# Norm weights inside the attention's turning product, and 16-bit integers in both quantisations

### Which function is being tuned?

```python
x = x + tanh(g_xattn[0]) * mlstm(layernorm(x), ctx, ctx, ifgate_w, ifgate_b, outnorm_w)
x = x + tanh(g_ffn[0]) * quantised_ffn(layernorm(x), W1, b1, W2, b2)
x = x + tanh(g_xattn[1]) * align(ctx, layernorm(x))        # dynamic time warping
x = x + tanh(g_ffn[1]) * experts(layernorm(x), ...)        # 8 experts

# mlstm, per head of 16 features (8 heads):
d_mat = exp(log_d - m)
s_mat = (q @ k.T) / 4 * d_mat
h = (s_mat @ v) / (max(|sum(s_mat)|, exp(-m)) + eps)
h = h * rsqrt(mean(h * h) + 1e-6) * (1 + outnorm_w)

# quantised_ffn: twice this, with gelu between
scale = (max(x) - min(x)) / 255                            # over the whole tensor
zp = clip(round(-min(x) / scale) - 128, -128, 127)
xq = clip(round(x / scale) + zp, -128, 127)
y = ((xq - zp) @ wq.T) * (scale * w_scale) + b
```

### Which lines change?

- **Turning product.** `tmat` (made by GpSimd: twice the identity's columns of the 17 used rows a head, then the same identity times the norm weights) is the moving operand of two float32 products of 132 columns in place of the two transposes. Bank 7 then holds each head's result and, beside it, the result times its weight. `keep` copies all 264 columns; `oall` has 16 slots instead of 32, so `keep` waits from b = 16 on for `x2_ready`. GpSimd and `late_norm` lose the product with `onw_b`. TensorE waits for `turn_made` before the loop.
- **List orders.** ScalarE does both exps and `keep_turned` before `keep`; `squares` and VectorE's `divisors` and `mean_squares` come one pass earlier; the statistics of half 0 move into the loop; the tail's list is reordered; TensorE turns B - 2 ahead of weighing B - 1; the product `ab2_b` moves ahead of the loop; the second root goes behind ScalarE's first normalisation.
- **Quantisation.** ScalarE scales and writes int16 (`xqi`, `hqi`, the same bytes as `xq`, `hq`); VectorE clips int16 and writes bf16, and signals TensorE itself. GpSimd's twelve conversions are gone. VectorE makes the first 512 columns of x alone. A gelu of one column (`gwarm`) stands ahead of the scaling. In the second layer `add2` and `x3_stats` run one block closer behind.

The diff, cut to its core:

```diff
+XCUTS = [(512, 1024), (1024, 2048), (2048, 3072), (3072, 4096)]
...
-        oall = Bm[:, 4352:8704].rearrange("p (b w) -> p b w", b=B)
+        oall = Bm[:, 4352:8576].rearrange("p (n w) -> p n w", n=16)
+        tmat = Bm[:, 10240:10504].rearrange("p (s c) -> p s c", s=2)
...
+        hqi = Bm[:, 0:8192].bitcast(I16).rearrange("p (c t) -> p c t", c=NC)
+        xqi = Bm[:, 8192:10240].bitcast(I16)
...
+        def kept(m):
+            return oall[:, 4 * (m % 4):4 * (m % 4) + 4, :].rearrange("p b (s w) -> p (b s) w", s=2)
+
         def heads(m):
-            return oall[:, 4 * m:4 * m + 4, :].rearrange("p b (h w) -> p (b h) w", h=NH)
+            return kept(m)[:, :, 0:4 * VW].rearrange("p n (j w) -> p n j w", j=4)
+
+        def gained(m):
+            return kept(m)[:, :, 4 * VW:4 * VW + 4 * DH].rearrange("p n (j w) -> p n j w", j=4)
+
+        def by_head(ap):
+            return ap.rearrange("p (n j w) -> p n j w", j=4, w=DH)
+
+        def spread_out(f):
+            return f.rearrange("p (n j) -> p n j", j=4).unsqueeze(3).to_broadcast([P, 8, 4, DH])
...
+            ident4 = identf[:].rearrange("p (j w) -> p j w", j=4)
+            for half in range(2):
+                pool.tensor_copy(tmat[:, half, 0:4 * VW].rearrange("p (j w) -> p j w", j=4), ident4[:, :, 0:VW])
             pool.wait_ge(S["gain_ready"], 1)
+            for half in range(2):
+                ins = pool.tensor_tensor(tmat[:, half, 4 * VW:4 * VW + 4 * DH].rearrange("p (j w) -> p j w", j=4), ident4[:, :, 0:DH],
+                                         onw_b[:, 64 * half:64 * half + 64].rearrange("p (j w) -> p j w", j=4), ALU.mult)
+            ins.then_inc(S["turn_made"], 1)
+            pool.wait_ge(S["turn_made"], 1)
...
             def normed(m):
-                t = osq[:, m % 2]
                 f = fin[:, 1, 32 * m:32 * m + 32]
-                chain(pool.tensor_tensor(t.rearrange("p (m w) -> p m w", w=DH), heads(m)[:, :, 0:DH], last(f, DH), ALU.mult), m, 3)
+                chain(pool.tensor_tensor(by_head(osq[:, m % 2]), gained(m), spread_out(f), ALU.mult), m, 3)
 
             def onto(m):
-                t4 = four(osq[:, m % 2])
-                chain(pool.tensor_tensor(t4, t4, rep(onw_b[:], 4), ALU.mult), m, 4)
-                pool.tensor_tensor(g4(xs, m), g4(xs, m), t4, ALU.add).then_inc(S["x2_ready"], 1)
+                pool.tensor_tensor(g4(xs, m), g4(xs, m), four(osq[:, m % 2]), ALU.add).then_inc(S["x2_ready"], 1)
...
-            for c in range(4):
-                w = slice(1024 * c, 1024 * c + 1024)
-                pool.wait_ge(S["x_cut"], c + 1)
-                pool.tensor_scalar(xq[:, w], xn_w1[:, w], 1.0, -MAGIC, ALU.mult, ALU.add).then_inc(S["xq_ready"], 1)
             pool.wait_ge(S["ln_done"], G4 + 4)
             pool.wait_ge(S["ln_half"], 1)
             pool.tensor_tensor(xs[:], xs[:], rep(ab2_b[:], B), ALU.add).then_inc(S["b2_added"], 1)
-
-            for nb in range(G4):
-                w = slice(512 * nb, 512 * nb + 512)
-                pool.wait_ge(S["h_cut"], nb + 1)
-                pool.tensor_scalar(hq[:, :, w], hid[:, :, w], 1.0, -MAGIC, ALU.mult, ALU.add).then_inc(S["hq_ready"], 1)
...
+                if b % 4 == 0 and b >= 16:
+                    act.wait_ge(S["x2_ready"], b // 4 - 3)
+                act.activation(oall[:, b % 16, :], bank(7, 0, 264), ACT.Copy).then_inc(S["o_kept"], 1)
...
             for b in range(B):
                 weights_exp(b, 0)
-                if b >= 2:
-                    keep(b - 2)
                 weights_exp(b, 1)
                 if b >= 1:
                     keep_turned(b - 1)
-                if b % 4 == 2 and b >= 6:
+                if b >= 2:
+                    keep(b - 2)
+                if b % 4 == 1 and b >= 5:
                     squares(b // 4 - 1)
...
             keep_turned(B - 1)
             keep(B - 1)
             squares(G4 - 1)
-            roots(G4 - 1)
             act.wait_ge(S["shift_ready"], 1)
             for b in range(16):
-                if b == 10:
+                if b == 1:
+                    roots(G4 - 1)
+                if b == 12:
                     ln(1, (1,))
                 ins = act.activation(xn[:, b, :], xs[:, b, :], ACT.Identity, scale=lnt[:, 7, b:b + 1], bias=lnt[:, 1, b:b + 1])
...
+            act.activation(gwarm, cst[:, 0:1], ACT.Gelu)
+
...
-                v = xn[:, 8 * c:8 * c + 8]
-                act.activation(v, v, ACT.Identity, scale=qs[:, 8:9], bias=cst[:, 2:3]).then_inc(S["x_scaled"], 1)
+                w = slice(*XCUTS[c])
+                act.activation(xqi[:, w], xn_w1[:, w], ACT.Copy, scale=qs[:, 8:9]).then_inc(S["x_scaled"], 1)
...
-                v = hid[:, :, 512 * nb:512 * nb + 512]
-                act.activation(v, v, ACT.Identity, scale=qs[:, 16:17], bias=cst[:, 2:3]).then_inc(S["h_scaled"], 1)
+                w = slice(512 * nb, 512 * nb + 512)
+                act.activation(hqi[:, :, w], hid[:, :, w], ACT.Copy, scale=qs[:, 16:17]).then_inc(S["h_scaled"], 1)
...
-                ts(q(3), q(2), -1.0, MAGIC + 127.0, ALU.mult, ALU.add)
-                link(ts(q(2), q(2), -1.0, MAGIC - 128.0, ALU.mult, ALU.add))
+                ts(q(3), q(2), -1.0, 127.0, ALU.mult, ALU.add)
+                link(ts(q(2), q(2), -1.0, -128.0, ALU.mult, ALU.add))
...
+            dve.tensor_tensor(ab2_b[:], ab2_b[:], tg[:, 2:3].to_broadcast([P, D]), ALU.mult)
...
                 if b % 4 == 0 and g >= 3:
-                    x_range(g - 3, 0)
+                    ins = x_range(g - 3, 0)
+                if b == 24:
+                    link(ins)
+                    ln_stats(1, 0)
+                if b % 4 == 1 and g >= 1:
+                    divisors(g - 1)
                 if b % 4 == 1 and g >= 3:
                     x_range(g - 3, 1)
                 if b % 4 == 2 and g >= 1:
-                    divisors(g - 1)
-                if b % 4 == 3 and g >= 1:
                     mean_squares(g - 1)
                 if b % 4 == 3 and g >= 2:
                     x_stats(g - 2)
...
                 link(dve.reciprocal(f, f))
-                link(dve.tensor_tensor(th, heads(m)[:, :, 0:DH], last(f, DH), ALU.mult))
-                link(dve.tensor_tensor(four(t), four(t), rep(onw_b[:], 4), ALU.mult))
+                link(dve.tensor_tensor(by_head(t), gained(m), spread_out(f), ALU.mult))
                 dve.tensor_tensor(g4(xs, m), g4(xs, m), four(t), ALU.add).then_inc(S["x2_ready"], 1)
 
             m = G4 - 1
-            ln_stats(1, 0)
             x_range(m - 2, 0)
-            x_range(m - 2, 1)
+            late_norm(m - 1)
             ln_scales(1, 0)
             dve.scalar_tensor_tensor(out=lnt[:, 1, 0:16], in0=lnt[:, 3, 0:16], scalar=-1.0, in1=lnt[:, 7, 0:16],
                                      op0=ALU.mult, op1=ALU.mult).then_inc(S["shift_ready"], 1)
-            late_norm(m - 1)
             divisors(m)
+            x_range(m - 2, 1)
+            mean_squares(m)
             x_stats(m - 1)
-            mean_squares(m)
-            x_range(m - 1, 0)
-            x_range(m - 1, 1)
             late_norm(m)
             x_stats(m)
-            link(x_range(m, 0))
+            link(x_range(m - 1, 0))
             ln_stats(1, 1)
+            x_range(m - 1, 1)
+            x_range(m, 0)
             link(x_range(m, 1))
             ln_scales(1, 1)
...
             dve.tensor_copy(qs[:, 8:9], qs[:, affine_x:affine_x + 1])
-            link(dve.tensor_tensor(qs[:, 12:13], qs[:, affine_x + 1:affine_x + 2], qs[:, 0:1], ALU.mult))
-            dve.tensor_tensor(ab2_b[:], ab2_b[:], tg[:, 2:3].to_broadcast([P, D]), ALU.mult).then_inc(S["scale_ready"], 1)
-            ln_apply(1, xs, xn, range(1, 2))
+            dve.tensor_tensor(qs[:, 12:13], qs[:, affine_x + 1:affine_x + 2], qs[:, 0:1], ALU.mult).then_inc(S["scale_ready"], 1)
+            first = xn_w1[:, 0:512]
+            dve.wait_ge(S["ln_half"], 1)
+            link(ts(xqi[:, 0:512], first, qs[:, affine_x:affine_x + 1], None, ALU.mult))
+            ts(xq[:, 0:512], xqi[:, 0:512], qs[:, affine_x + 2:affine_x + 3], qs[:, affine_x + 3:affine_x + 4],
+               ALU.max, ALU.min).then_inc(S["xq_first"], 1)
 
             def cut_x(c):
-                v = xn_w1[:, 1024 * c:1024 * c + 1024]
+                w = slice(*XCUTS[c])
                 dve.wait_ge(S["x_scaled"], c + 1)
-                ts(v, v, qs[:, affine_x + 2:affine_x + 3], qs[:, affine_x + 3:affine_x + 4], ALU.max, ALU.min).then_inc(S["x_cut"], 1)
+                ts(xq[:, w], xqi[:, w], qs[:, affine_x + 2:affine_x + 3], qs[:, affine_x + 3:affine_x + 4],
+                   ALU.max, ALU.min).then_inc(S["xq_ready"], 1)
             cut_x(0)
-            ln_apply(1, xs, xn, range(2, 3))
+            ln_apply(1, xs, xn, range(1, 3))
             cut_x(1)
             ln_apply(1, xs, xn, range(3, 4))
...
             for nb in range(G4):
-                v = hid[:, :, 512 * nb:512 * nb + 512]
+                w = slice(512 * nb, 512 * nb + 512)
```

(23 more changed lines are left out.)

19 lines of the change are left out of this document (9 added, 10 removed).

### What did one profiled run look like?

One profiled execution on the slowest core, in us unless ns is written; L12 is line 12 of the kernel. 1 busy time (PEld: TensorE's weight loads), 2 busy tenths in 40 slices (PEclk: granted clock), 3 DMA queues, 4 the chain that ended last, 5 costly groups with the idle time before them and its releaser, 6 DMA issues.

```text
span 903.9 us, 16672 instructions
## 1 busy us (share of the span) xinstructions
PE 617.6 (68%) x5953; PEld 437.7 (48%) x6037; DVE 676.0 (75%) x1896; ACT 430.6 (48%) x892; POOL 196.3 (22%) x160
## 2 busy tenths in 40 slices
PE   4957999923425830000170479999999999999998
PEld 3943444411124630000160376777666777777776
DVE  6658467788979659899799875655666778878775
ACT  2425455457762363333560436556554445445543
POOL 3000168611436002221000036777000000000000
PEclk9999999975555985555585758999999999999999
DMA  7000000000001000000040000000000000001000
GB/s 195 24 1 0 2 1 1 2 1 1 1 14 33 1 1 1 9 12 12 14 140 0 1 1 1 2 2 1 1 2 13 2 13 0 12 0 35 0 13 13
DMA packets 20747, 13.12 MB, mean 15 GB/s; under 512 B 1580, under 2 KB 19240, under 8 KB 20680
## 3 DMA queue, kind: packets, MB, share of 16 engines
q1 hardware_dynamic: 20680, 12.27, 4.9%
HBM read 9.12 MB, written 2.10 MB: 12 GB/s over the span
## 4 chain that ended last, share of the span: by engine, by line
PE 55%; DVE 33%; issue 5%; ACT 5%; SPq 1%; DMA 1%; DVEq 0%; POOL 0%; ACTq 0%; POOLq 0%
PE PS L1494 7%; PE PS L1509 6%; PE PS L1511 6%; PE PS L1510 6%; PE PS L1495 6%; DVE Bm L1078 5%; DVE rowm L1090 5%; PE PS L1493 5%; DVE A L1073 4%; PE PS L1268 2%; PE PS L1334 2%; DVE hmm L1015 2%; DVE hmm L1016 2%; DVE A L728 2%; PE PS L1344 2%
## 5 line engine op out<-in xcount | busy, mean ns | idle before, releaser
L691 ACT ACTIVATE A<-PS,small_t 128x512 f32<-128x512 f32 x256 | 168.4, 688 | 123.9 <-PE PS L1495 122.4
L1509 PE MATMUL PS<-kT_w,A 128*128 128x128 bf16 x1024 | 174.8, 219 | 0.0
L1510 PE MATMUL PS<-kT_w,A 128*128 128x128 bf16 x1024 | 174.8, 219 | 0.0
L1511 PE MATMUL PS<-kT_w,A 128*128 128x128 bf16 x1024 | 174.7, 219 | 0.0
L1184 DVE TENSOR_TENSOR A<-A 128x512 bf16<-128x512 f32 x192 | 123.5, 690 | 12.0 <-ACT A L691 10.8
L1446 PE MATMUL PS<-identf,slab 128*128 128x128 f32 x128 | 21.1, 321 | 125.2 <-ACT xn_w L658 121.8
L1509 PEld LDWEIGHTS PS<-kT_w,A 128*128 128x128 bf16 x1024 | 100.2, 98 | 11.3 <-issue 4.6
L1510 PEld LDWEIGHTS PS<-kT_w,A 128*128 128x128 bf16 x1024 | 100.2, 98 | 6.6
L1494 PE MATMUL PS<-A,xn_w 128*128 128x512 bf16 (+1 forms) x256 | 98.2, 384 | 3.6 <-issue 0.4
L1511 PEld LDWEIGHTS PS<-kT_w,A 128*128 128x128 bf16 x1024 | 100.2, 98 | 0.0
L1495 PE MATMUL PS<-A,xn_w 128*128 128x512 bf16 (+1 forms) x256 | 98.3, 384 | 0.0
(11 more groups left out here) (287 smaller groups left out, 1279.1 us busy)
## 6 DMA issues: line engine op xcount, KB each, us to landing
slab<-in_L_ffn_w_dram SPq DMA_DIRECT2D x16, 256.0 KB, 3.1
xs<-in_x_dram SPq DMA_DIRECT2D x4, 512.0 KB, 6.3
cs<-in_ctx_dram SPq DMA_DIRECT2D x4, 512.0 KB, 6.8
out_dram<-xs SPq DMA_DIRECT2D x8, 256.0 KB, 2.3
A<-Bm SPq DMA_DIRECT2D x9, 64.0 KB, 2.0
...
```

The source lines that it names most:

```text
L691: act.activation(hf[:, e % 2, c, :], bank(c), ACT.Gelu_apprx_tanh, bias=b1).then_inc(S["h_gelu"], 1)
L1509: pe.matmul(o, hh[:, e % 2, c, t], w2h[:, e, c, :], start=(c == 0 and k == 0), stop=False, skip_group_check=True)
L1510: pe.matmul(o, hh[:, e % 2, c, t], w2l[:, e, c, :], start=False, stop=False, skip_group_check=True)
L1511: ins = pe.matmul(o, hl[:, e % 2, c, t], w2h[:, e, c, :], start=False, stop=(c == NC - 1), skip_group_check=True)
```

### What were the times without the change?

| | us |
|---|---|
| median of 3 runs | 905.29 (905.22 to 906.47) |
| the profiled execution: its time | 905.67 |
| its span, first to last instruction | 903.9 |
| VectorE busy | 676.0 (75%) |
| TensorE busy | 617.6 (68%) |
| ScalarE busy | 430.6 (48%) |
| GpSimd busy | 196.3 (22%) |

### What happened to the run time?

Change in run time: -1.4%.

The changed kernel takes 892.6 us (891.94 to 894.43, median of four runs) where the kernel before took 905.88 (905.22 to 906.51) on the same chip: a ratio of 0.9857 (0.9838 to 0.9876). The profiled execution took 891.94, with a span of 890.2, against 905.67 and 903.9. It is faster by 13.7 in the profiles and 13.3 in the medians, where 15.8 was predicted.

A forecast was written before the change was run, and what follows sets the result against it. Bound: TensorE alternating with ScalarE in the attention loop, then VectorE almost without a break. Terms from loop start to second quantisation summed to -15.8, taking 905.67 to 889.9; stated forecast 889.7, range 885.5 to 896.5.

The forecast's parts named there:

- rival 2: Quantisation: VectorE's int16 cut is slow, 1.2 us giving 892.6 or 2.2 us giving 898.2; chance 0.12.
- rival 4: Attention loop: granted clock falls after TensorE's longer pause; +3 (893) with recovery, 960 if all passes slow; chance 0.05.
- Loop start: Ahead of the attention loop: TensorE's wait for the turning matrix shifts everything by +1.0 (bounds +0.4 to +1.5).
- Order in the loop: Attention passes: later keep removes a 0.39 wait, turning product adds 0.24; pass 3.267 to 3.12, -4.25 in all.
- Rival 3: Attention loop: the turning product costs four transposes, a pass 3.72, total 907.1, no change; chance 0.04.
- The statistics at b = 24: Attention loop: layer statistics moved to pass 24 may meet GpSimd and cost 0.3, inside the range.
- Last pass and tail: End of attention: VectorE's last product ends earlier, -1.4; tail loses statistics and weight products, net -2.5; bias product -0.3.
- First quantisation: From scale_ready to the first gelu: 5.9 shrinks to 3.15, -2.75.
- rival 5: First quantisation: a copy needing another table undoes the early table load, 890.5 to 891.2; chance 0.03.
- The addition holds VectorE: First feed-forward layer: VectorE's cut of block 1 waits for the end of GpSimd's 8.86 us addition, +2.9.
- Rival 1: First feed-forward layer: GpSimd's addition does not hold VectorE for its whole length, 2.9 more gained, 886.8; chance 0.12.
- Second quantisation: Second feed-forward layer: GpSimd leaves, VectorE's int16 cut takes 0.67; scaling start to last normalisation 41.9 to 33.4, -8.5.

The follow-up runs named there:

- a kernel with the old start: Kernel before with only the second feed-forward layer quantised to int16 and cut by VectorE: 899.42 us, ratio 0.9915.
- the last kernel: Changed kernel with transposes and separate norm-weight products, GpSimd's addition and clearing held back, 32 idle products instead of 16: 881.79 us, ratio 0.9724.

### Why was the prediction right, and where its size was off?

The sign, the stages and their order came out as written; the time, 892.6, lies 2.9 above the 889.7 and inside the range. The time alone could not have told this: rival 2, with int16 cuts of 1.2, stood at 892.6 as well, and rival 4 at 893. The rows exclude the first and show part of the second. By its steps:

**Loop start: mis-sized, +2.25 against +1.0, beyond its bound of +1.5.** Three parts make it up. The wait for the turning matrix cost 1.33 (9.82 against 8.49 from the idle products to the loop) where 1.0 was taken. The program's part ahead of it came 0.23 sooner, which is no work of the change. And the term had left out what rival 4 named, a fall of the granted clock after the longer pause, followed by a recovery. It came, at about 83.4 us, for about two passes, and cost 1.15 where the rival had put 3. The rival had 0.05, of it 0.03 for a fall with a recovery, because the clock had stayed full through the pause of 2.96. That pause was in fact 2.75: the record of the loop's first product is missing from that trace, and its weight load stands at 81.58. In the two profiles of the changed kernel the pause was 4.38 and 4.50, and the clock fell in both. What the prediction did not ask is how long the idle products take: with 4.12 for them instead of 5.75, the pause was 4.37 in a kernel with the old start, and the clock fell there too.

**Order in the loop: right.** The order alone gives passes of 2.87, where 2.88 was read as TensorE's own time, and 12.7 in all. The product adds 0.27 a pass against 0.24, which lies inside its bounds. Two instructions for one was the right count. The groups by line from 100 to 160 us (operation, count, busy time, mean of one, idle time before) of the changed kernel, and of the kernel before:

```profile
L1378 PE MATMUL PS<-Bm 128*128 128x132 f32 x76 | 13.6, 302 | 0.0
```

```profile
L1353 PE MATMUL PS<-identf,Bm 128*128 128x128 f32 x38 | 8.3, 301 | 0.0
```

An instruction is as long as a transpose's, 302 ns against 301, and there are 76 instead of 38. Rival 3, four transposes' worth, is excluded by this. The Trainium skill (TensorE: Matmul & The Clock Gate, "Terms") names a transpose mode that is four times faster for float32. This trace does not agree for this shape: the factor is two. With 3.147 instead of 3.12 the 29 passes gave 0.8 less.

**The statistics at b = 24: 0.6, not 0.3.** One pass takes 3.73, because `ln_stats` delays VectorE's products and TensorE waits for them. The prediction said that they may meet GpSimd, at 0.3, and left this out of its sum. They did meet: two of their steps took 1.04 and 1.15 beside GpSimd's products for another group, where a step takes 0.17 alone.

```profile
162.66 1.06 POOL L445 TENSOR_TENSOR A<-Bm,slab 128x512 f32<-128x512 f32 x1
162.71 1.04 DVE L752 TENSOR_TENSOR lnt<-bns 128x16 f32<-128x16 f32 x1
163.79 1.30 POOL L448 TENSOR_TENSOR xs<-xs,A 128x512 f32<-128x512 f32 x1
163.98 1.15 DVE L746 TENSOR_SCALAR lnt<-lnt 128x16 f32<-128x16 f32 x1
```

**Last pass and tail: -4.1 together against -4.2.** The last product ends 2.09 behind the scores, not 1.76; the tail gave 3.0 instead of 2.8.

**First quantisation: right.** 2.98 from scale_ready to the first gelu (3.15 said). No second table load stands in the trace; rival 5 did not come.

**The addition holds VectorE: right, and shown.** The cut came at 213.05 and lasted 3.82, where some 4 were forecast; held back, the addition costs nothing (-2.9 in the stage, -4.0 in the medians), and in pieces the cut waits for one piece. Rival 1 is excluded. An operation of 1.46 us had predicted one of 8.86. The Trainium skill (SBUF — State Buffer, "SBUF: two separate sides") calls the port pair of the two engines an exclusive lock for a whole instruction, and this agrees: the cut ended 0.28 behind the instruction that was running, both with 3.5 us and with 0.9 us of it left when the cut began. The section limits the lock to some forms of VectorE's operations; the reductions here were not held (2.28 beside the addition).

**Second quantisation: right in mechanism, 0.9 short.** The int16 cut takes 0.80, from start to start 0.72, where 0.67 was taken from bf16; rival 2 with 1.2 or 2.2 is excluded. The missing 0.9 is GpSimd's clearing beside VectorE's small steps of the layer statistics, 1.1 in the profiled execution and absent from the second one. The prediction had freed GpSimd of its conversions and not asked what it would do next, though it had done just that for the addition one stage earlier.

**Behind 287 us:** from the last normalisation to the first step of the alignment it is 24.49 (24.47 before). From there to the end it is 578.95 against 580.13, and between 579.1 and 581.7 in the other profiles, so the 1.2 are no gain of the change. They are luck: without them the sum would have been 3.2 short.

Together, for the profiled execution: +1.25 at the start, +1.4 in the loop (0.8 for the longer product, 0.6 at b = 24), +0.3 at its end and +0.9 in the second layer; -0.6 in the three stretches between; -1.2 behind. That is the 2.05 between the 889.9 of the sum and 891.94.

Left open: why 16 idle products take 4.1 us in one execution and 5.8 in another. In the changed kernel their weight loads come 0.43 us apart until 76.29, which is the pace of such products at 1.2 GHz (at 83.73 and 84.16), and six then come in 1.18; so they begin at half pace, for a time that varies, though the view by stretches gives 1.00 there. Open too is what costs 1.1 ahead of the alignment in the last kernel.
